# A sum of sixteen slot tiles as four additions, and expert weights loaded in pieces, in a soft mixture of experts

### What does this kernel compute?

```python
def _L1_ffn_ref(x, phi_w, phi_b, expert_w, expert_b):      # 64 experts x 32 slots
    logits = (jnp.einsum('tzd,ed->tze', x, phi_w) + phi_b).reshape(t, z, n, p)
    D = jax.nn.softmax(logits, axis=3)
    C = jax.nn.softmax(logits, axis=2)
    X_tilde = jnp.einsum('tznp,tzd->npd', D, x)
    ...
    Y_tilde = jnp.einsum('npd,ndH->npH', X_tilde, expert_w) + expert_b[:, None, :]
    Y = jnp.einsum('tznp,npH->tzH', C, Y_tilde)
    return Y
```

### What does the change do?

In the combine one reduction that reads 16 tiles with a stride is replaced by four additions of contiguous halves, 1024, 512, 256 and 128 elements a partition, each waiting for the one before; the scratch is `slotX`. The expert weights are loaded in 16 pieces of four experts, and the biases in four, one piece after every third store of logits. The first two loads of rows are issued after the store of unit 40 in place of after the last store. Waits are adapted.

```diff
+        sums8 = slotX[:, 0:8 * P].rearrange("p (a b) -> p a b", b=P)
...
             def soft(s):
-                sp_.dma_start(We, a["L1_ffn_expert_w"].rearrange("n d h -> d n h")).then_inc(sem("we"), 16)
                 ebs = a["L1_ffn_expert_b"].rearrange("(s j) h -> j s h", j=EPT)
-                for j in range(EPT):
-                    sp_.dma_start(eb[PSLOT * j:PSLOT * (j + 1), :, :], ebs[j].partition_broadcast(PSLOT))\
-                        .then_inc(sem("we"), 16)
-                for u in range(UNITS):
-                    sp_.wait_ge(sem("Lc"), UNITS * s + u + 1)
-                    sp_.dma_start(lrows[P * (u // 2):P * (u // 2 + 1), HW * (u % 2):HW * (u % 2 + 1)], Lc[:, u % RING, :])\
-                        .then_inc(sem(f"got{u % RING}"), 16)
-                for t in range(TILES):
+
+                def expert_weights(i):
+                    if i < ST:
+                        sp_.dma_start(We[:, EPT * i:EPT * (i + 1), :],
+                                      a["L1_ffn_expert_w"][EPT * i:EPT * (i + 1), :, :].rearrange("n d h -> d n h")).then_inc(sem("we"), 16)
+                    elif i < ST + EPT:
+                        j = i - ST
+                        sp_.dma_start(eb[PSLOT * j:PSLOT * (j + 1), :, :], ebs[j].partition_broadcast(PSLOT)).then_inc(sem("we"), 16)
+
+                def load_rows(t):
...
+                for u in range(UNITS):
+                    sp_.wait_ge(sem("Lc"), UNITS * s + u + 1)
+                    sp_.dma_start(lrows[P * (u // 2):P * (u // 2 + 1), HW * (u % 2):HW * (u % 2 + 1)], Lc[:, u % RING, :])\
+                        .then_inc(sem(f"got{u % RING}"), 16)
+                    if u % 3 == 2:
+                        expert_weights(u // 3)
+                    if u == UNITS // 2 + PER_BATCH:
+                        load_rows(0)
+                        load_rows(1)
+                for t in range(2, TILES):
+                    load_rows(t)
...
                 def tree(t):
                     v = first + t
                     dve.wait_ge(sem("Ec"), 2 * (v + 1))
+                    if v:
+                        dve.wait_ge(sem("tree"), v)
+                    E = Ec[t % RING]
+                    chain(dve.tensor_tensor(sums8, E[:, 0:8, :], E[:, 8:16, :], ALU.add))
+                    chain(dve.tensor_tensor(sums8[:, 0:4, :], sums8[:, 0:4, :], sums8[:, 4:8, :], ALU.add))
+                    chain(dve.tensor_tensor(sums8[:, 0:2, :], sums8[:, 0:2, :], sums8[:, 2:4, :], ALU.add))
                     if t >= 2:
                         dve.wait_ge(sem("total"), v - 1)
-                    dve.tensor_reduce(part[t % 2], Ec[t % RING].rearrange("p a b -> p b a"), AX, ALU.add).then_inc(sem("tree"), 1)
+                    dve.tensor_tensor(part[t % 2], sums8[:, 0, :], sums8[:, 1, :], ALU.add).then_inc(sem("tree"), 1)
```

More of the change, by code:

```diff
@@ L1626, in soft @@
                     if g == 0:
-                        dve.wait_ge(sem("we"), 16 * (1 + EPT) * (s + 1))
+                        dve.wait_ge(sem("we"), 16 * (ST + EPT) * (s + 1))
+                        for r in range(RING):
+                            dve.wait_ge(sem(f"got{r}"), stored_rows(s, UNITS - 1))
                     dve.tensor_tensor(Yt[:, 4 * g:4 * (g + 1), :], pbank(4 + g).rearrange("p (s h) -> p s h", h=D),
@@ L2148, in slot_outputs @@
                     pe.wait_ge(sem("slot_r"), 2 * (s + 1))
-                    pe.wait_ge(sem("we"), 16 * (1 + EPT) * (s + 1))
+                    pe.wait_ge(sem("we"), 16 * (ST + EPT) * (s + 1))
                     pe.wait_ge(sem("lnz"), first + 1)
```

### Where does the old version spend its time?

How to read it: one execution, slowest core, us unless ns; L and a number is a source line. 1 busy time by engine, 2 the same in 40 slices (tenths; PEclk the granted TensorE clock), 3 DMA queues, 4 the chain that set the end, 5 groups by cost and what they waited for, 6 DMA issues and landing times.

```text
span 2195.6 us, 27563 instructions
## 1 busy us (share of the span) xinstructions
PE 1762.0 (80%) x8020; PEld 1078.4 (49%) x8020; DVE 1715.1 (78%) x2014; ACT 1158.7 (53%) x2789; POOL 1584.8 (72%) x860
## 2 busy tenths in 40 slices
PE   4099786888888842996899978788897699978898
PEld 3067632333333521775333347787443233338887
DVE  5223488999999950334899989999787699989997
ACT  2332286555555423223899963333457599964432
POOL 3735307999999664451799988663696599998992
PEclk9999998999999955998999999999899799999999
DMA  8123293444545221323533344431551633344442
GB/s 271 49 83 110 100 155 115 173 172 173 172 176 176 92 60 50 96 87 132 192 143 144 148 169 138 149 133 60 164 160 32 211 143 143 143 182 154 154 166 65
DMA packets 130136, 298.40 MB, mean 136 GB/s; under 512 B 13984, under 2 KB 69059, under 8 KB 121713
## 3 DMA queue, kind: packets, MB, share of 16 engines
q1 hardware_dynamic: 121842, 280.82, 39.0%
q0 software_dynamic: 8192, 16.30, 2.2%
HBM read 192.38 MB, written 105.25 MB: 136 GB/s over the span
## 4 chain that ended last, share of the span: by engine, by line
DVE 40%; PE 23%; issue 17%; POOL 10%; ACT 4%; DMA 2%; SPq 2%; another core or an unknown queue 1%; DVEq 1%; POOLq 0%; PEldq 0%; ACTq 0%; PEld 0%
DVE c_b L1594 9%; DVE arena L1552 5%; PE ps L1848 5%; PE ps L1835 5%; DVE arena L1598 5%; DVE arena L1558 5%; DVE arena L1550 4%; PE ps L1982 4%; POOL arena L625 2%; DVE arena L1491 2%; POOL arena L650 2%; POOL slot_inputs L576 2%; SPq L504 1%; PE ps L2143 1%
## 5 line engine op out<-in xcount | busy, mean ns | idle before, releaser
L2143 PE MATMUL ps<-arena 128*128 128x128 f32 x2048 | 258.3, 288 | 39.8 <-DVE arena L1598 39.2
L658 POOL TENSOR_TENSOR arena<-arena 128x864 f32<-128x864 f32 x128 | 210.3, 1643 | 103.9 <-DVE arena L1550 101.1
L2143 PEld LDWEIGHTS ps<-arena 128*128 128x128 f32 x2048 | 248.2, 202 | 52.3 <-DVE arena L1598 45.5
L2061 PE MATMUL ps<-c_phiT,arena 128*128 128x512 f32 x512 | 247.3, 607 | 31.8 <-DVE arena L1552 31.3
L2070 PE MATMUL ps<-arena 128*128 128x512 f32 x512 | 251.3, 614 | 13.9 <-POOL arena L650 13.9
L650 POOL TENSOR_TENSOR arena<-arena 128x1024 f32<-128x1024 f32 x128 | 246.7, 1929 | 0.0
L1594 DVE TENSOR_REDUCE c_b<-arena 128x128 f32<-128x2048 f32 x64 | 239.4, 3741 | 5.1 <-ACT arena L1007 5.1
L588 POOL DMA_INDIRECT token_outputs<-arena x128 | 124.6, 973 | 149.9 <-DVE arena L1381 112.2
L679 POOL TENSOR_TENSOR XN<-XN,arena 128x2048 f32<-128x2048 f32 x32 | 172.4, 5394 | 74.8 <-DMA XN<-logit_rows 74.7
L1598 DVE TENSOR_TENSOR arena<-arena,c_b 128x2048 f32<-128x2048 f32 x64 | 196.7, 3075 | 0.0
L964 ACT ACTIVATE arena<-arena 128x32 f32<-128x32 f32 x640 | 195.7, 311 | 0.0
(11 more groups left out here) (238 smaller groups left out, 3720.4 us busy)
## 6 DMA issues: line engine op xcount, KB each, us to landing
arena<-input_gates SPq DMA_DIRECT2D x128, 512.0 KB, 3.7
logit_rows<-arena SPq DMA_DIRECT2D x128, 512.0 KB, 2.6
arena<-logit_rows SPq DMA_DIRECT2D x32, 1024.0 KB, 4.9
XN<-logit_rows SPq DMA_DIRECT2D x32, 1024.0 KB, 4.9
arena<-value_rows SPq DMA_DIRECT2D x32, 512.0 KB, 5.2
arena<-slot_inputs SPq DMA_DIRECT2D x32, 258.0 KB
arena<-in_L_ffn_w SPq DMA_DIRECT2D x32, 256.0 KB
arena<-token_outputs SPq DMA_DIRECT2D x16, 512.0 KB, 7.7
```

The lines of the kernel that those rows point to most:

```text
L2061: ins = pe.matmul(pbank(2 * h + c), xts[:, r // 2, :], phiT[:, at:at + CHUNK], start=True, stop=True)
L2143: ins = pe.matmul(token_bank(s, t)[:, P * at:P * (at + 1)], Ec[t % RING][:, j, :], Yt[:, j, :], start=(j == 0), stop=(j == ST - 1))
```

### What were the times without the change?

| | before |
|---|---|
| median of 3 runs | 2198.4 us (2198.33 to 2202.63) |
| profiled execution, its span | 2197.4 us, 2195.6 us |
| busy: PE, DVE, ACT, POOL | 1762.0, 1715.1, 1158.7, 1584.8 us |
| sum of slot tiles, L1594 on DVE | 64 of 3741 ns, 239.4 us |
| weighing, L1598 on DVE | 64 of 3075 ns, 196.7 us |
| subtraction, L679 on POOL | 32 of 5394 ns and 32 of 5635 ns |
| copy of logits, L943 on ACT: idle before it for a store of `logit_rows` | 31.2 us |
| share of L1594 in the chain that ended last | 9% |

### What did the forecast say?

VectorE and GpSimd taking turns in the two combines was taken to set the change: 2198 + 60 (second layer) + 50 (first) - 10 (last tiles) - 30 (store waits) = 2268 us; range 2215 to 2315, 8 of 10.

### What happened to the run time?

Run time went up by 3.9%.

The changed kernel takes 2287.79 us (median of 8 runs, 2282.8 to 2290.22) against 2199.87 us of the kernel before beside it: ratio 1.0393, 95% interval 1.0382 to 1.0405. It is 88 us slower; the forecast was 2268 us, 2215 to 2315. The profiled execution took 2287.7 us with a span of 2285.9.

The account below looks back on a forecast made before the run.

Parts of the forecast that it names:

- this exclusion: In both combines, a VectorE instruction with two SBUF operands and a GpSimd subtraction do not run together; a one-operand reduction overlaps.
- The gain of the loads: ScalarE's waits of 8.17 and 23.04 us for stores behind the whole expert weight load go: nearly -30 us.
- the tile of the combine: Second combine: a tile goes from about 6.6 to 8.8 us, +2.2 over some 27 tiles, +60 us.
- the +50: First layer's combine, with its layernorm work between: about +50 us.
- The ends: Last five tiles of each combine, after the last subtraction, win about 1 us each: -10 us.
- The forecast's way to the faster side: Additions slip into GpSimd's gaps, a tile stays at 6.6 us, only stalls and tails change: about 2160 us; faster 0.13.

### Why was the prediction right in direction and range, and short in one term?

**What slowed the kernel is that the four additions and GpSimd's subtraction exclude each other, while the reduction ran beside it.** Additions alone in the kernel before made it 115.3 us slower (2313.7 against 2198.4 us). With the subtraction left out of both, the additions made it 42.3 us faster (2090.0 against 2132.3 us). The forecast rested on this exclusion, read from a few rows: in the trace of before, a weighing with two operands in SBUF started at 2043.09, waited for a subtraction that ended at 2043.90 and ended 2.14 us later, while a reduction from 2046.56 took its usual 3.74 us during the next one. After the change a 128-wide addition of 0.29 us takes up to 4.51. The Trainium skill, "SBUF — State Buffer", section "Who interferes with whom", states the rule: a VectorE instruction with two SBUF inputs and a GpSimd instruction that reads SBUF contend for a shared port that is an exclusive lock, so that the order of issue decides which one waits, and `tensor_reduce` never contends on trn2. The traces agree on both sides: the additions' 4.5 us, and the reduction's 3.55 to 3.86 us in all 64 tiles, against 3.55 to 3.81 with the subtraction left out. The trace of before also shows that the second operand in SBUF decides, and not the kind of instruction: a `tensor_tensor` of the same 1024 elements with one operand in SBUF and one in PSUM (L1584) took 1.22 us all four times, each inside a subtraction, while an addition of 1024 elements with both in SBUF took up to 5.56 us. From the view of L1594 and the timeline, both before:

```profile
L1594 DVE TENSOR_REDUCE c_b<-arena x64: 3550/3753/3856, 1292.6 to 2175.6; 128x128 f32<-128x2048 f32 x64
...
1286.14 9.07 POOL L679 TENSOR_TENSOR XN<-XN,arena 128x2048 f32<-128x2048 f32 x2
...
1288.79 1.22 DVE L1584 TENSOR_TENSOR arena<-arena,ps 128x1024 f32<-128x1024 f32 x1 [0.50 <-PE ps L2095]
```

**The gain of the loads was sized right.** It was forecast as nearly 30 us, the 8.17 and 23.04 us in which ScalarE waited for stores behind the load of all expert weights. The stretches before the two combines got 10.9 and 19.3 us shorter, and the loads alone made the kernel 31.5 us faster.

**The term that was short is the tile of the combine.** A tile was forecast at 4.4 us of subtraction, 2.15 of weighing and 2.2 of additions, about 8.8 us in place of 6.6, and the two combines at +100 us in all: +45 for the first and +55 for the second, with the gain at their ends taken off. They took +51.2 and +69.3, 120.5 us. In the middle of the second combine 22 tiles, from its sixth sum to its 28th, took 203.24 us (2042.66 to 2245.90), 9.24 us each, against 145.03 us (2006.57 to 2151.60), 6.59 each, before. The tile of before was read rightly, and the change cost 2.65 us a tile there and not 2.2. VectorE's own part is 4.85 us a tile where no subtraction is in its way (two additions of the same width start at 2120.93 and 2125.78), not 2.15 + 2.2. The forecast took the weighing by its time behind a subtraction and the additions by the rate per element with small starts; each of the five instructions pays its own start and end, 2.28 + 2.62 us on record.

On the 22 tiles this is 10 of the 14.3 us that were missed in the second combine. Another 4 lie in its first five tiles, 58.50 us in place of 43.45, 15.1 more and not 11: each addition of the first tile stands behind a subtraction. In the first combine, where layernorm work lies between, the +50 was not worked out by tiles, and its miss of 6 us is not split here. The ends were right: there a tile takes 4.85 us in place of 5.82 (weighings at 2161.18 and 2167.00 before), one us less.

**The forecast's way to the faster side was that the additions slip into gaps of GpSimd and a tile stays at 6.6 us. They did slip into gaps, and the tile became longer all the same.** More than half of the instructions on each of the five lines take their own time, by the medians. Between the subtraction that ends at 2117.48 and the one that starts at 2128.22 VectorE runs two weighings (2118.73, 2123.57) and two whole sums (from 2120.93 and 2125.78) with no wait. But these gaps are not free time. Before the subtractions GpSimd idles 149.9 + 84.5 = 234.4 us, against 74.7 + 9.4 = 84.1 before the change, waiting for rows. The loads of rows wait for TensorE's transposes of an earlier tile (L2140), and these stand in TensorE's queue behind a product that waits for VectorE's last addition (L1614). After the change the loads waited 56 times for the transposes, 524.5 us in total, and the product 33 times for the addition, 176.4 us. So GpSimd gets new rows only as VectorE gets on, and then holds VectorE up again: the two engines' times add up, 4.5 + 4.85 us against the 9.24 measured. With the subtraction in four pieces the kernel took 2254.1 us and the waits summed to 202 us in place of 234: what counts is chiefly that sum, and the length of one instruction counts much less.

### What carries over to other kernels?

Before a reduction with one SBUF operand is replaced by additions with two, look at what GpSimd does at the same time: an instruction that is shorter alone (2.62 us against 3.74) can be the longer one beside GpSimd. Read the minimum and maximum of a line, not its mean or the engine's busy share: a median of 292 ns with a maximum of 4511 is a wait inside the instruction. And judge a change with two halves by each alone, since here one half gained 31.5 us and the other lost 115.3.

### What did the runs show of the hardware that was not expected?

VectorE's scaling of a 128-wide tile with one SBUF tensor operand (`tensor_scalar`, L1257 after, L1243 before) waits for GpSimd too, though it has no second tensor operand. Its view in the two traces, before and then after (durations ns min/median/max):

```profile
L1243 DVE TENSOR_SCALAR stage<-X,ln_s x112: 314/340/2034, 8.6 to 1570.1; 128x128 f32<-128x128 f32 x112
```

```profile
L1257 DVE TENSOR_SCALAR stage<-X,ln_s x112: 314/341/4557, 8.5 to 1610.6; 128x128 f32<-128x128 f32 x112
```

After the change four of them, started at 1368.88, took 5.32 us, behind a subtraction that had started at 1368.77; four in a free stretch take 1.11 us (from 1562.33). Before the change none of them met a subtraction, and the longest, 2034 ns, lies behind the first combine, beside another instruction of GpSimd. The same section of the Trainium skill's "SBUF — State Buffer" counts `tensor_scalar` among the instructions that can take the shared port, in a two-port mode; the 5.32 us agree, though no run here isolated the mode.

Cutting a subtraction into quarters, with no work removed, made the changed kernel 34 us faster.
